# Two chunks of a two-layer transformer schedule change places: the K projection of the next sequence goes ahead of the second normalisation of this one

## The diff under test

In HEAD, once, and in RING, which is walked five times, the token k0 goes ahead of norm_m. In RING one scan tile that stood ahead of norm_m now stands behind turn_m. Nothing else differs; every engine's order follows the list. In the second pass of HEAD, and in TAIL, the order stays.

```diff
-    fold0_1 p a p a p a o p o fold0_2 t fold0_3 merge0 q0 proj0 norm_m k0 v0 turn_m up_0 up_1 up_2 stackq0
+    fold0_1 p a p a p a o p o fold0_2 t fold0_3 merge0 q0 proj0 k0 norm_m v0 turn_m up_0 up_1 up_2 stackq0
...
     pack0 a p s turn_a a s s recip0 q0 p s s s a o p s s hold1 a s s p s s scale0 o a s s s stackq0 p proj0
-    a s s p s norm_m k0 v0 turn_m s a s s s p up_0 up_1 up_2 s t a s s s o s s s nm1b up_3 up_4 up_5 p
+    a s s p k0 norm_m v0 turn_m s s a s s s p up_0 up_1 up_2 s t a s s s o s s s nm1b up_3 up_4 up_5 p
```

## What the kernel has to compute

```python
mod = silu(cond) @ Wada + bada                       # shift, scale and gate for both halves
xm = layernorm(x, g1, be1) * (1 + sc_a) + sh_a
x = x + gt_a * attention(xm, Wqkv, Wproj, bproj)     # causal, 16 heads
xm = layernorm(x, g2, be2) * (1 + sc_m) + sh_m       # norm_m, turn_m
x = x + gt_m * (gelu(xm @ W1 + b1) @ W2 + b2)        # up_*, down_*
# layer 1
h = gamma * layernorm(x) + beta                      # norm_1, turn_1
h1 = attention1(h) @ Wp.T + bp + x                   # not causal
out = gamma * layernorm(h1) + beta + h1              # gain1, close1
```

## The kernel as it stood

| | before |
|---|---|
| time, median of 3 | 1219.19 us (1219.05 to 1224.78) |
| profiled execution | 1219.05 us, span 1217.3 us |
| PE busy | 1159.9 us (95%) |
| DVE busy | 834.3 us (69%) |
| ACT busy | 655.6 us (54%) |
| POOL busy | 279.9 us (23%) |
| granted TensorE clock | 0.985 |

### Its profile

The page is one execution under the profiler, slowest core; times in us unless marked ns, Lnnn a source line. Parts: engine busy times, 40 slices in busy tenths (PEclk is TensorE's granted clock), DMA queues, the critical chain, the costliest instruction groups (busy, mean ns, idle before and its releaser), DMA issues.

```text
span 1217.3 us, 17995 instructions
## 1 busy us (share of the span) xinstructions
PE 1159.9 (95%) x6462; PEld 583.3 (48%) x6462; DVE 834.3 (69%) x1620; ACT 655.6 (54%) x1184; POOL 279.9 (23%) x379
## 2 busy tenths in 40 slices
PE   9889999999999999999999999999999999999996
PEld 6345644464445534464444643446344553445332
DVE  4735689448972698737985488846787369864784
ACT  1263355746556655556565465564545655553574
POOL 1232231303430123301332023220233102310012
PEclk9899999999999999999999998999989999999999
DMA  6503132304231052301532033320423205300301
GB/s 201 178 7 99 36 105 39 105 18 123 66 83 59 19 158 48 102 21 56 131 73 87 19 95 74 82 79 18 123 65 76 66 2 138 69 18 30 101 23 44
DMA packets 59186, 89.31 MB, mean 73 GB/s; under 512 B 12914, under 2 KB 23762, under 8 KB 59098
## 3 DMA queue, kind: packets, MB, share of 16 engines
q1 hardware_dynamic: 57550, 86.83, 25.6%
q10 hardware_dynamic: 1548, 1.33, 0.4%
HBM read 24.41 MB, written 4.70 MB: 24 GB/s over the span
## 4 chain that ended last, share of the span: by engine, by line
PE 70%; DVE 15%; ACT 5%; SPq 4%; DMA 3%; issue 2%; POOL 1%; ACTq 0%; DVEq 0%; POOLq 0%
PE X L1097 18%; PE OP L993 12%; PE SC L1005 10%; PE X L1028 9%; PE X L1154 9%; PE X L1128 8%; DVE MX L797 7%; SPq L440 4%; ACT E L656 3%; PE X L1031 2%; PE X L1112 1%; DVE STAT L804 1%; DVE PART L883 1%; DMA RS<-OE 1%; ACT XT L687 1%
## 5 line engine op out<-in xcount | busy, mean ns | idle before, releaser
L797 DVE TENSOR_REDUCE MX<-X 128x1 f32<-128x512 f32 (+3 forms) x864 | 516.4, 660 | 173.2 <-PE X L1031 100.6
L656 ACT ACTIVATE E<-SC 128x512 f32<-128x512 f32 (+1 forms) x864 | 438.7, 592 | 275.8 <-PE SC L1005 237.5
L1028 PE MATMUL X<-KS,QS 96*128 96x512 bf16 (+3 forms) x1024 | 277.0, 347 | 17.4 <-DVE MX L797 12.4
L1005 PE MATMUL SC<-QS,KS 99*128 99x512 bf16 (+3 forms) x1024 | 261.3, 344 | 16.6 <-ACT E L656 11.1
L993 PE MATMUL OP<-E,V 128*32 128x512 f32 (+3 forms) x2048 | 211.7, 530 | 0.7 <-POOL E L565 0.4
L1005 PEld LDWEIGHTS SC<-QS,KS 99*128 99x128 bf16 x1024 | 89.5, 98 | 171.4 <-ACT E L656 90.1
L1028 PEld LDWEIGHTS X<-KS,QS 96*128 96x128 bf16 x1024 | 93.0, 98 | 146.3 <-DVE MX L797 67.8
L565 POOL TENSOR_SCALAR_AFFINE_SELECT E<-E 128x512 f32<-128x512 f32 x128 | 91.4, 721 | 221.9 <-ACT E L656 221.9
L1128 PE MATMUL X<-XT,WQKV 128*128 128x512 f32 x256 | 117.1, 598 | 5.9 <-DVE MX L797 4.6
L1154 PE MATMUL X<-XT,W 128*128 128x512 f32 x256 | 115.5, 596 | 1.1 <-ACT XT L687 1.1
L1097 PE MATMUL X<-W,HID 128*128 128x256 f32 x512 | 114.0, 380 | 0.1
(11 more groups left out here) (96 smaller groups left out, 912.2 us busy)
## 6 DMA issues: line engine op xcount, KB each, us to landing
QS<-PART SPq DMA_DIRECT2D x192, 128.0 KB, 2.4
KS<-PART SPq DMA_DIRECT2D x192, 128.0 KB, 2.5
OC<-OE SPq DMA_DIRECT2D x56, 128.0 KB, 3.9
RB<-recip_sums SPq DMA_DIRECT2D x56, 128.0 KB, 2.6
ROW<-row_vectors SPq DMA_DIRECT2D x8, 512.0 KB, 3.8
XIN<-in_x SPq DMA_DIRECT2D x7, 512.0 KB, 4.8
out<-OUT SPq DMA_DIRECT2D x7, 512.0 KB, 2.9
W<-in_w SPq DMA_DIRECT2D x2, 1024.0 KB, 6.3
```

Source lines behind the costliest of these rows:

```text
L656: a.activation(E[:, at["tick"].index() % 3, heads, lo:T], SC[(at["head"].index() + j) % 3][:, 0:len(banks[j]) * (T - lo)] .rearrange("p (h ...
L797: v.reduce_max(MX[:, qt, heads], psum.rearrange("p (h k) -> p h k", k=w), AX.X, negate=True)\
L1005: ins = t_.matmul(SC[(at["head"].index() + j) % 3][:, cols], KS[stacks(layer, b)][0:ALL_ROWS, 4 * g + h, kt * P:kt * P + P], QS[stacks(lay ...
L1028: ins = t_.matmul(bank[:, h * w:h * w + w], QS[stacks(layer, b)][0:CUT_ROWS, heads.start + h, qt * P:qt * P + P], KS[stacks(layer, b)][0:C ...
```

## Timing with the edit

New time over old: 1.0063, so slower.

| | before | after |
|---|---|---|
| time, median of 6 | 1219.49 us (1217.87 to 1224.78) | 1228.18 us (1226.33 to 1230.70) |
| after / before | | 1.0063, 95% interval 1.0039 to 1.0088 |
| profiled execution | 1219.05 us, span 1217.3 us | 1228.83 us, span 1227.1 us |
| granted TensorE clock, same executions | 0.985 | 0.979 |

The account below looks back on a forecast made before the run. The prediction took TensorE to bound the kernel, busy for 95% of the span. Removing waits of 4.6 + 0.7 = 5.3 us from 1219.2 us gave 1213.9 us, range 1209.5 to 1218.5.

Parts of the forecast that it names:

- XN would end near 506.1, still ahead of turn_m at about 506.7: Steady pass, VectorE: X32 (1.28 us) runs ahead of XN (1.37 us), and XN still ends before TensorE reaches turn_m.
- The strongest other side named: At turn_m: XN late behind X32, whose second waits for ScalarE; 9 us lost against 5.3 gained; chance of slower 0.06.
- The bank part: At k0's second PSUM bank, each steady pass: with one scan tile fewer ahead, TensorE's 0.93 us wait goes, 4.6 us in all.
- The first pass: At turn_m in the first pass: X32 fits into VectorE's wait for RSTD, so TensorE's 0.69 us wait for X32 goes.

## Looking back

### Why the prediction was wrong

The prediction said 1213.9 us, by taking away two short waits of TensorE: 4.6 us where k0, the K projection of the next sequence, claimed its second PSUM bank, and 0.7 us at the first turn_m, where TensorE transposes the normalised tile XN. The measured time was 1228.18 us, 0.63% above before (0.39% to 0.88%). Both waits did go; what came in their place was larger.

**The main cause, by number.** norm_m writes XN on VectorE; for k0 VectorE writes X32, the low part of the projection, and GpSimd cuts X32 into two bf16 parts. Moving k0 ahead of norm_m moved it ahead on GpSimd too. GpSimd then ran its two cuts of k0 (1.14 and 2.12 us) while VectorE wrote XN, instead of behind that. VectorE's four operations on XN took 3.98 us in place of 1.37 us, and TensorE, which transposes XN next, waited 8.5 us in all, up to 1.9 us in each of the six changed places. With GpSimd's order alone put back, so that the cuts came behind XN, XN took 1.37 us, those waits vanished, and the kernel took 1212.66 us, 0.88% under before (0.63% to 1.14%; the kernel before took 1221.27 us beside it) instead of 0.63% over. DMA traffic was not the cause: beside 214 GB/s XN took 1.38 us in the first pass of the kernel before, while 165 GB/s were moved beside the long XN.

**The step that failed: "XN would end near 506.1, still ahead of turn_m at about 506.7".** It counted X32 at 1.28 us and XN, behind it, at 1.37 us. The order on VectorE was foreseen rightly, and with the cuts behind XN turn_m did start without a wait. The duration of XN was not: 1.37 us was taken from a row in which GpSimd had nothing to do beside it, and it became 3.98 us. In the kernel before, GpSimd waited for all of XN before it added a bias to XR, and the cuts of k0 came after that, so the cuts and this XN never met. The prediction did say that GpSimd would now cut k0 first, but it counted only that the transfers of the cut parts into KS would start earlier, and did not ask which VectorE operation would run at that moment. The trace of before held the warning in several places. A VectorE addition with both inputs in SBUF, 0.69 us everywhere else, took 1.50 us beside the second cut of q0, which is the same GpSimd operation on the Q projection. These are two rows of the timeline of before, of each engine alone:

```profile
92.81 1.50 DVE L916 TENSOR_TENSOR XR<-XR,TMP 128x512 f32<-128x512 f32 x1
```
```profile
91.17 2.59 POOL L600 TENSOR_TENSOR PART<-X,PART 128x1024 bf16<-128x1024 f32 x1
```

And VE, a VectorE TENSOR_SCALAR of four columns, took 0.17 us as a rule but 1.3 us in seven passes, each time beside a GpSimd addition that had begun 1.1 us earlier. These are its durations over the whole span (ns, min/median/max), and one pair of rows:

```profile
L814 DVE TENSOR_SCALAR VE<-MV x32: 169/170/1307, 6.7 to 1211.4; 128x4 f32<-128x4 f32 x32
```
```profile
318.35 1.30 DVE L814 TENSOR_SCALAR VE<-MV 128x4 f32<-128x4 f32 x1
```
```profile
317.26 2.36 POOL L577 TENSOR_TENSOR RH<-TMP,ROW 128x1024 f32<-128x1024 f32 x1 [3.38 <-DVE TMP L927]
```

The operation that writes XN itself, 0.41 us as a median, took 0.68 to 0.73 us in four places of the trace of before (in norm_a and norm_1), each time beside a GpSimd mask of 0.63 to 0.82 us.

The Trainium skill has the rule, in "SBUF — State Buffer", section "Who interferes with whom": VectorE's second pair of SBUF ports is GpSimd's only one, a tensor_scalar in a mode of two ports can ask for it, and who issues second is blocked for the other's whole instruction. The Trainium skill's page "VectorE: DVE Perf Modes", section "Mode 2×_2P — use both read ports for one tensor", says that such a mode is open to float32 tensor_scalar from SBUF, as XN is. The traces agree with the blocking: the XN operation ahead of the first cut kept its 0.40 us, and the next two took 1.13 and 2.29 us, each ending 0.15 us behind the end of a cut. That XN ran in such a mode, and that the ports are what the two engines met on, is the account of the Trainium skill and not shown here; the runs show that the meeting of the two costs the time.

**The strongest other side named: turn_m late by 1.5 us in six places, about 1223 us.** The symptom was right and its size nearly so (8.5 us against 9), but by luck: the cause given, that the second X32 waits for ScalarE, was wrong. With X32 still ahead of XN and only the cuts put back, turn_m didn't wait.

**The bank part: right, and too small.** With the one scan tile (a score matmul whose maximum VectorE takes) moved behind turn_m and nothing swapped, the wait at k0's second bank went and the kernel took 1212.33 us, 0.87% under before (0.57% to 1.17%). The stretch from the first matmul of proj0, which precedes k0, to the first of up_0, which follows turn_m, fell from 15.91 to 14.50 us in each of five steady passes, 1.41 us where 0.93 us was counted. k0's eight matmuls took 3.60 us in one run instead of 1.88 and 1.98 us around the wait, which gives 0.26 us. The other 0.22 us is the tile itself: it gives 0.22 us back where it stood, and in its new place the time from the first transpose of turn_m to up_0 stays 2.85 us with one tile more.

**The first pass: right in itself.** With the cuts put back the same stretch of the first pass gained 0.88 us (13.46 to 12.58 us) where 0.7 us was forecast; with the cuts as changed it lost 1.63 us.

**The clock.** The profiled executions were granted 0.985 before and 0.979 after. That may add to the 9.8 us between their spans, but it isn't the main cause: the stretch from proj0 to up_0 lengthened from 15.91 to 16.74 us in each steady pass at a granted clock of 1.00 in both traces, and the loss went when GpSimd's order was put back.

### What to carry to other kernels

When a list orders all engines at once, moving a chunk moves it on every one of them: for each engine write down which operations now run side by side, not only who waits for whom. A duration from a trace holds only with the neighbours it had there, and a VectorE operation from SBUF to SBUF should be priced again when a GpSimd operation comes to lie beside it. Such a meeting shows as a long operation and not as a wait, so look first for a row whose longest instance is far over its median (0.17 us and 1.31 us for VE here); and try the parts of a change apart, since here one moved tile was worth -0.87% and the swap beside it hid it.

### What the runs showed of the hardware

- The slowing went by kind of operation. VectorE's 32 copies of V from PSUM took 0.41 to 0.43 us each in the kernel before, the 8 with GpSimd idle and the 24 beside a GpSimd operation alike. The 32 operations for X32 of q0 and k0, with one input in PSUM and one in SBUF, took 0.68 to 0.69 us each, with GpSimd idle or not. The operations that ran long were from SBUF to SBUF: XN, VE, and operations with two inputs in SBUF.
- It ran in both directions. GpSimd's cuts lost little beside XN, which went from 1.37 to 3.98 us: they took 1.14 and 2.12 us beside it and 1.04 and 2.12 us behind it. But where GpSimd began just behind a VectorE operation with two inputs in SBUF, GpSimd ran long and VectorE did not. In the kernel before, the second cut of q0 took 2.59 us once, in place of 2.13 us, when it began 0.08 us behind the start of such an addition, and a mask that takes 0.63 us as a median took 1.54 us when it began 0.16 us behind the start of a VectorE multiplication, which kept its 1.21 us:

```profile
311.38 1.21 DVE L950 TENSOR_TENSOR OC<-OC,RB 128x1024 f32<-128x1024 f32 x1
```
```profile
311.54 1.54 POOL L565 TENSOR_SCALAR_AFFINE_SELECT E<-E 128x512 f32<-128x512 f32 x1 [2.14 <-ACT E L656]
```

- The mean granted clock of one core running alone differed between executions of the same kernel. In 16 executions of the kernel before it went from 0.976 to 0.983, with 1227.65 us at 0.976 and 1218.12 us at 0.983; in 23 of the changed kernel from 0.971 to 0.987, with 1241.69 us at 0.971 and 1220.02 us at 0.987. That is as large as the effects studied here, so stretches with equal work inside the traces were the sharper measure.
